# V in two scaled fp16 parts, and the second layer norm's scale and shift on GpSimd

### What is the reference?

```python
h = jnp.maximum(_layernorm(x), 0.0)
# graph layer
top1 = jnp.argmax(h.mean(axis=1) @ router_w + router_b, axis=-1)
out = adj @ (h @ expert_w[top1])
mean, var = per-expert mean and variance of out over its graphs and nodes
x = x + relu((out - mean[top1]) * rsqrt(var[top1] + 1e-5) * gamma[top1] + beta[top1])
# attention
h = jnp.maximum(_layernorm(x), 0.0)
q, k, v = split_heads(h @ Wq.T), split_heads(h @ Wk.T), split_heads(h @ Wv.T)
a = q @ k.T * D ** -0.5 + (adj + adj)
p = softmax(where(any(a != 0), a, -inf)); p = where(isnan(p), 0, p)
x = x + (p @ v) @ Wo.T
```

### Which lines change?

V is multiplied by a scale computed on the chip (from the sum of squares of V's weights) and kept as two fp16 parts, the first by ScalarE and the second by VectorE; the inverse scale is applied where the softmax scales are copied. The product with P takes two matmuls where it took three. GpSimd applies the second layer norm's scale and shift to x1; the relu stays in the copy of the transposed tile. At the start, the first graph's first product waits for the high parts of the experts alone, and one low part in four is made by GpSimd. Between the phases the sums of 31 graphs are made ahead of the last one's, two graphs' scale and shift are made in phase one and the other 30 graphs' in phase two, and the first y is shared by GpSimd and ScalarE. (`graph_sums` and `expert_sums` hold the former lines, by slices of graphs.)

```diff
-VW = 3 * HD
+VW = 2 * HD
+V_TOP = 2.0 ** 15
...
+        kept_onehot = kept[:, 480:480 + E * B].rearrange("p (e b) -> p e b", e=E)
+        eab = kept[:, 480 + E * B:480 + E * B + 2 * E * KT].rearrange("p (s e k) -> p s e k", s=2, e=E)
+        def apply_bn_to(dve, bs, then):
+            count = bs.stop - bs.start
+            pv = kept[:, 0:E * KT * count].rearrange("p (b k e) -> p b k e", b=count, k=KT)
+            for s in range(2):
+                then(dve.tensor_tensor(pv, kept_onehot[:, :, bs].rearrange("p e b -> p b e").unsqueeze(2).to_broadcast([P, count, KT, E]),
+                                       eab[:, s].rearrange("p e k -> p k e").unsqueeze(1).to_broadcast([P, count, KT, E]), ALU.mult))
+                then(dve.tensor_reduce(bn_apply[:, s, bs], pv, AX_X, ALU.add))
...
-                sp.wait_ge(expert_lo_ready, KT * E)
+                sp.wait_ge(expert_lo_dve, (KT - 1) * E)
+                sp.wait_ge(expert_lo_pool, E)
...
+                def expert_low(e):
+                    k = KT * (e + 1) - 1
+                    pool.wait_ge(expert_hi_ready, k + 1)
+                    pool.tensor_tensor(expert_lo[:, k], raw_w[:, k], expert_hi[:, k].bitcast(F32),
+                                       ALU.subtract).then_inc(expert_lo_pool, 1)
                 normaliser(0, 0)
+                expert_low(0)
                 normaliser(0, 1)
+                for e in range(1, E):
+                    expert_low(e)
                 split_adj(0, 0)
                 split_adj(0, 1)
...
+                pool.wait_ge(wv_square_taken, 1)
+                pool.tensor_tensor(v_scale[:, 0:1], wv_square[:, 2:3], neg_half[:, 0:1], ALU.pow).then_inc(v_scale_ready, 1)
...
+                act.wait_ge(attn_hi_ready, 3 * KT)
+                act.wait_ge(ht_in_psum, B)
+                for n in range(2):
+                    if n == 1:
+                        act.wait_ge(wv_square_ready, 1)
+                    act.activation(h[:, 1], attn_hi[:, 2 * KT + HALF * n:2 * KT + HALF * (n + 1)].bitcast(F32), ACT.Square,
+                                   accum_out=wv_square[:, n:n + 1]).then_inc(wv_square_ready, 1)
...
+                            graph_sums(slice(0, B - 1), B - 1)
+                            return
...
+                def last_graph():
+                    dve.wait_ge(out_t_ready, B)
+                    for k in range(KT):
+                        op = dve.bn_stats(out_moments[:, B - 1, k], out_t[:, 1, k])
+                    op.then_inc(out_moments_ready, 1)
+                    graph_sums(slice(B - 1, B), B)
+                    expert_sums()
+                    for s in range(2):
+                        then(dve.tensor_tensor(emean[:, s], esum[:, s], ecount.unsqueeze(2).to_broadcast([P, E, KT]), ALU.mult))
+                    then(dve.tensor_tensor(etmp, emean[:, 0], emean[:, 0], ALU.mult))
+                    then(dve.tensor_tensor(evar, emean[:, 1], etmp, ALU.subtract))
+                    dve.tensor_scalar(evar, evar, BN_EPS, None, ALU.add).then_inc(bn_var_ready, 1)
+                    then(dve.tensor_copy(kept_onehot, onehot))
+                    dve.wait_ge(wv_square_in_psum, 1)
+                    dve.tensor_scalar(wv_square[:, 2:3], ps_ht[:, 0, 0:1], -2.02 * D / V_TOP ** 2, 1e-36, ALU.mult, ALU.max).then_inc(wv_square_taken, 1)
+                    dve.wait_ge(bn_inv_step, 1)
+                    then(dve.tensor_tensor(eab[:, 0], einv, bn_gb[:, 0], ALU.mult))
+                    then(dve.tensor_tensor(etmp, emean[:, 0], eab[:, 0], ALU.mult))
+                    then(dve.tensor_tensor(eab[:, 1], bn_gb[:, 1], etmp, ALU.subtract))
+                    apply_bn_to(dve, slice(0, 2), then)
+                    dve.wait_ge(v_scale_ready, 1)
+                    dve.reciprocal(v_scale[:, 1:2], v_scale[:, 0:1])
                 pair(0, False)
                 with hinted(dve, 1, PAIRS - 1) as i:
...
-                for s in range(2):
-                    pv = pick.rearrange("p e k b -> p (e k b)").rearrange("p (b k e) -> p b k e", b=B, k=KT)
-                    then(dve.tensor_tensor(pv, onehot.rearrange("p e b -> p b e").unsqueeze(2).to_broadcast([P, B, KT, E]),
-                                           eab[:, s].rearrange("p e k -> p k e").unsqueeze(1).to_broadcast([P, B, KT, E]), ALU.mult))
-                    then(dve.tensor_reduce(bn_apply[:, s], pv, AX_X, ALU.add))
+                last_graph()
...
-                    for n, (s, m) in enumerate(HILO):
+                    first = isinstance(b, int) and b == 0
+                    for n, (s, m) in enumerate((HILO[0], HILO[2], HILO[1]) if first else HILO):
                         if (s, m) == (1, 0):
                             pe.wait_ge(ht_lo_ready, KT // HALF * (b + 1))
+                        if first and t == 0 and m == 1:
+                            pe.wait_ge(expert_lo_dve, (KT - 1) * E)
+                            pe.wait_ge(expert_lo_pool, E)
                         for k in range(KT):
...
-                pe.wait_ge(expert_lo_ready, KT * E)
+                pe.wait_ge(expert_hi_ready, KT * E)
...
+                pe.wait_ge(wv_square_ready, 2)
+                pe.wait_ge(ht_lo_ready, KT // HALF * B)
+                for n in range(2):
+                    op = pe.matmul(ps_ht[:, 0, 0:1], wv_square[:, n:n + 1].to_broadcast([P, P]), neg_half[:, 0:1],
+                                   start=(n == 0), stop=(n == 1))
+                op.then_inc(wv_square_in_psum, 1)
...
-ACT_AT = {"n0": -802, "n1": -793, "h0": -728, "h1": -707, "qk0": -565, "v0": -491, "v1": -352, "qk1": -157, "qk2":
-    -118, "qk3": 703, "W0": 956, "W1": 1589, "O0": 999, "O1": 1138, "O2": 1822, "O3": 1892}
+ACT_AT = {"h0": -728, "h1": -707, "qk0": -565, "v0": -491, "v1": -352, "qk1": -157, "qk2": -118, "qk3": 703, "W0":
+    956, "W1": 1589, "O0": 999, "O1": 1138, "O2": 1822, "O3": 1892}
...
-    v = sb("v", [P, 2, NT, H, VW], BF16)
+    v = sb("v", [P, 2, NT, H, VW], F16)
...
-            for k in range(KT):
+            for k in range(HALF if isinstance(i, int) and b == 0 else KT):
...
-        def split_v(i, u, t):
-            n = NT * (2 * i + u) + t + 1
-            rest = v_rest[:, t].rearrange("p (h d) -> p h d", h=H)
-            wait_alone(pool, v_rest_ready, n)
-            pool.tensor_copy(v[:, u, t, :, HD:2 * HD], rest).then_inc(v2_ready, 1)
-            pool.wait_ge(v2_ready, n)
-            pool.tensor_tensor(v[:, u, t, :, 2 * HD:3 * HD], rest, v[:, u, t, :, HD:2 * HD],
-                               ALU.subtract).then_inc(v3_ready, 1)
+            if not isinstance(b, int) or b > 0:
+                wait_alone(pool, h2t_in_psum, 2 * b)
+            wait_alone(pool, ln_ready, n + 1)
+            pool.tensor_scalar(h2[:, t], x1[:, u, t], ln_scale[:, t:t + 1], ln_shift[:, t:t + 1], ALU.mult, ALU.add
+                               ).then_inc(h2_ready[t], 1)
...
+        pool.wait_ge(bn_rest_step, 4)
...
-        def normalise(i, u, t):
-            b = 2 * i + u
-            wait_past(act, h2t_in_psum, 2 * b)
-            act.wait_ge(ln_ready, NT * b + t + 1)
-            act.activation(h2[:, t], x1[:, u, t], ACT.Relu, bias=ln_shift[:, t:t + 1], scale=ln_scale[:, t:t + 1]
-                           ).then_inc(h2_ready[t], 1)
...
-            act.activation(v[:, u, t, :, 0:HD], ps_g[:, t].rearrange("p (h d) -> p h d", h=H), ACT.Copy).then_inc(v1_ready, 1)
+            act.activation(v[:, u, t, :, 0:HD], ps_g[:, t].rearrange("p (h d) -> p h d", h=H), ACT.Copy,
+                           scale=v_scale[:, 0:1]).then_inc(v1_ready, 1)
...
-            act.activation(ot_raw[:, half], ps_r[:], ACT.Copy).then_inc(scale_copied, 1)
+            act.activation(ot_raw[:, half], ps_r[:], ACT.Copy, scale=v_scale[:, 1:2]).then_inc(scale_copied, 1)
...
+        act.wait_ge(scale_shift_ready, 1)
+        act.wait_ge(landed[0], 32)
+        for k in range(HALF, KT):
+            act.activation(y[:, k], y[:, k], ACT.Identity, bias=scale_shift[:, 1, k:k + 1],
+                           scale=scale_shift[:, 0, k:k + 1]).then_inc(first_y_ready, 1)
...
-        def v_remainder(i, u, t):
+        def v_low(i, u, t):
             dve.wait_ge(v1_ready, NT * (2 * i + u) + t + 1)
-            dve.tensor_tensor(v_rest[:, t].rearrange("p (h d) -> p h d", h=H), ps_g[:, t].rearrange("p (h d) -> p h d", h=H),
-                              v[:, u, t, :, 0:HD], ALU.subtract).then_inc(v_rest_ready, 1)
+            dve.scalar_tensor_tensor(out=v[:, u, t, :, HD:VW], in0=ps_g[:, t].rearrange("p (h d) -> p h d", h=H),
+                                     scalar=v_scale[:, 0:1], in1=v[:, u, t, :, 0:HD],
+                                     op0=ALU.mult, op1=ALU.subtract).then_inc(v_lo_ready, 1)
...
+        apply_bn_to(dve, slice(2, B), then)
...
             if t == 0:
+                if isinstance(i, int) and b == 0:
+                    pe.wait_ge(first_y_ready, HALF)
                 pe.wait_ge(y_ready, b + 1)
...
-                pe.wait_ge(v_rest_ready, NT * b + t)
```

(80 more changed lines are left out.)

### Where does the old version spend its time?

How to read it: one execution, slowest core, us unless ns; L and a number is a source line. 1 busy time by engine, 2 the same in 40 slices (tenths; PEclk the granted TensorE clock), 3 DMA queues, 4 the chain that set the end, 5 groups by cost and what they waited for, 6 DMA issues and landing times. The chain is left out here.

```text
span 1588.0 us, 53967 instructions
## 1 busy us (share of the span) xinstructions
PE 1475.4 (93%) x16642; PEld 1271.4 (80%) x16642; DVE 1266.9 (80%) x4209; ACT 1229.2 (77%) x3633; POOL 1118.7 (70%) x1387
## 2 busy tenths in 40 slices
PE   3999999993899999999999999999999999999985
PEld 2888888883788888888888888888888888888874
DVE  5555555554888898989989998989898899989884
ACT  4555555541888889988899998989888899989884
POOL 3333443432788888888888888888888888888864
PEclk9999999996999999999999999999999999999998
DMA  5443334422689877777777877777877777777876
GB/s 186 146 144 135 131 133 144 145 93 80 121 158 169 155 165 165 167 165 178 168 154 164 169 167 160 159 167 165 166 170 176 159 159 168 167 167 155 167 115 122
DMA packets 599204, 243.99 MB, mean 154 GB/s; under 512 B 545906, under 2 KB 562290, under 8 KB 599154
## 3 DMA queue, kind: packets, MB, share of 16 engines
q1 hardware_dynamic: 599154, 243.38, 67.9%
HBM read 75.52 MB, written 33.55 MB: 69 GB/s over the span
## 5 line engine op out<-in xcount | busy, mean ns | idle before, releaser
L849 POOL TENSOR_TENSOR prob<-prob 128x512 f16<-128x512 f32 x512 | 594.8, 1170 | 106.3 <-ACT prob L937 95.8
L929 ACT ACTIVATE prob<-a,least 128x256 f32<-128x256 f32 x1024 | 507.9, 499 | 2.6 <-POOL prob L849 1.6
L1018 DVE CUSTOM_DVE_ANT_0 a<-ps_s,bias 128x256 f32<-128x256 f32 x1024 | 375.0, 419 | 55.1 <-PE ps_s L1150 44.5
L1120 PE MATMUL ps_g<-h2t,attn_hi 128*128 128x256 f32 x2048 | 337.2, 287 | 3.0 <-DVE out_t L1006 2.3
L1026 DVE TENSOR_REDUCE nonzero<-a 128x2 f32<-128x512 f32 x512 | 336.9, 679 | 0.0
L937 ACT ACTIVATE prob<-prob 128x512 f16<-128x512 f32 x512 | 314.9, 622 | 7.5 <-DMA pt<-prob 4.6
L1120 PEld LDWEIGHTS ps_g<-h2t,attn_hi 128*128 128x128 f32 x2048 | 284.1, 190 | 13.5 <-DVE result L1050 7.3
L1169 PE MATMUL ps_o<-pt,v 128*32 128x256 f16 x6144 | 181.8, 274 | 31.3 <-POOL v L840 28.6
L1120 PE MATMUL ps_g<-h2t,attn_lo 128*128 128x256 f32 x1024 | 206.9, 284 | 0.0
L1169 PEld LDWEIGHTS ps_o<-pt,v 128*32 128x32 bf16 x6144 | 160.6, 97 | 45.8 <-issue 33.7
L929 ACT ACTIVATION_READ_ACCUMULATOR prob<-a,least 128x1 f32 x1024 | 194.4, 190 | 0.0
(11 more groups left out here) (109 smaller groups left out, 2594.2 us busy)
## 6 DMA issues: line engine op xcount, KB each, us to landing
x_in<-in_x SPq DMA_DIRECT2D x32, 512.0 KB, 4.3
out_t_scratch<-out_t SPq DMA_DIRECT2D x32, 512.0 KB, 3.0
h<-in_x SPq DMA_DIRECT2D x32, 512.0 KB, 4.8
out_t<-out_t_scratch SPq DMA_DIRECT2D x32, 512.0 KB, 3.9
out<-result SPq DMA_DIRECT2D x64, 256.0 KB, 2.3
adj_t_in<-in_adj_t SPq DMA_DIRECT2D x32, 256.0 KB, 3.3
adj_in<-in_adj SPq DMA_DIRECT2D x32, 256.0 KB, 4.9
pt<-prob SPq DMA_TRANSPOSE x512, 3.3
```

The lines of the kernel that those rows point to most:

```text
L849: pool.tensor_tensor(prob16[:, h % 4, 1], prob[:, h % PROBS], prob16[:, h % 4, 0], ALU.subtract).then_inc(p_lo_ready, 1)
L929: op = act.activation(prob[:, h % PROBS, t], a[:, h % AS, t], ACT.Exp, bias=least[:, h % AS, t:t + 1], scale=-1.0, accum_out=row_sum[:, u, ...
L1018: op = dve.tensor_tensor_reduce(a[:, h % AS, t], ps_s[:, h % QUAD, t], bias[:, u, t], -1.0, BIG, ALU.add, ALU.min, least[:, h % AS, t:t + 1])
L1120: op = pe.matmul(ps_g[:, QK_BANK[t], w * N:(w + 1) * N], (attn_hi, attn_lo)[s][:, w * KT + k, t * P:(t + 1) * P], h2t[:, m, k], start=((s, ...
```

### How fast was the old version?

| what | before |
|---|---|
| time, median of 3 runs | 1591.73 us (1590.79 to 1592.18) |
| the profiled execution: its own time / span of the profile | 1589.76 us / 1588.0 us |
| mean granted TensorE clock | 0.984 |
| busy: PE, DVE, ACT, POOL | 1475.4, 1266.9, 1229.2, 1118.7 us |
| POOL, y times scale plus shift (L820), 128x256 | 556 ns each |
| POOL, cast of V's remainder (L838), 128x512 | 613 ns each |
| ACT, the last eight expert tiles' high parts (L332) | 8 in 4.25 us from 19.28 us |
| PE, first matmul with an expert (L549) | 27.73 us |

### Faster or slower?

The kernel now needs 1.3% less time.

The changed kernel takes 1571.64 us, median of 4 runs (1570.18 to 1572.83), against 1591.77 us (1590.79 to 1592.18): 20.1 us less, a ratio of 0.9874 with a 95% interval of 0.9858 to 0.9889. The profiled execution took 1570.18 us, its span 1568.4 us.

A forecast was written before the change was run, and what follows sets the result against it. TensorE was taken to pace phase two (about 35.4 of 36.5 us a graph), with the chain to h2 limiting the gain. 1591.7 - 37 (31 graphs) - 8 (start and between phases) = about 1547 us, range 1518 to 1577.

The forecast's parts named there:

- only the second PV pair's 0.9 us is free of the chain to h2: Phase two, each graph: the second PV pair's 0.9 us saving lies outside the way from the second y transpose to h2.
- the first pair's 0.9 us and the 0.8 us wait turn into waiting: Phase two: TensorE finishes the first PV pair earlier, reaches the h2 transposes almost 2 us early and waits there.
- 1.2 us a graph are won, 37 us over 31 graphs: Phase two: the second PV pair's 0.9 us plus VectorE stalling less, taken as 1.2 us a graph, 37 us in all.
- 8 us are won between the phases and at the start: 5 us off TensorE's 19.49 us idle between the phases, 3 us off the start by beginning on high expert parts alone.
- h2 comes 0.4 us later from GpSimd: Phase two: with GpSimd applying scale and shift, in operations of about 1.1 us, h2 arrives some 0.4 us later.
- the way to slower by GpSimd's queue: h2 work in GpSimd's queue delays probability splits and P transposes; 1 us a graph net, about 1610; slower given 0.04.
- Two sums beside the forecast: TensorE as sole limit: 84 us off, to about 1503; 1 us a graph slower net of savings: about 1610.

### Why was the prediction partly right and too large?

The cause of the measured 20 us (1591.8 to 1571.6): the change takes 1.7 us of busy time a graph off TensorE (35.40 to 33.73 us) and the 0.8 us wait for GpSimd's part of V. But the frame, from one graph's h2 transposes to the next's, shrank only by 0.80 us (36.48 to 35.68), since other ways through it, by which h2 and the transposed P arrive, end within a few tenths of a microsecond of TensorE's own. And TensorE's new idle time let its clock fall: with useless matmuls in that idle time the changed kernel took 1560.5 us, 11.1 us less.

- **That only the second PV pair's 0.9 us is free of the chain to h2, and the first pair's 0.9 us and the 0.8 us wait turn into waiting.** (A pair is the product of P and V for eight of the 16 heads.) Right in its mechanism. From the second y transposes to the h2 transposes, the stretch with the first pair, it takes 6.0 us in the mean and took 5.9; the rest of the frame, with the second pair, went from 30.6 to 29.7 us, 0.9 us less. With the low product of the second pair issued twice, so that this pair alone has as much work as before, the frame was 36.46 us, that of the kernel before, so the first pair's cut alone is worth nothing. With the low product of heads 0 to 3 issued four times in place of once, 1.3 us more of busy time a frame, the frame stayed at 35.68 us. The wait stands one step earlier than forecast: before heads 4 to 7, 1.84 us for the transposed P, and not before the h2 transposes; but h2 was ready just 0.06 us before that half of the pair had ended.

This is the changed kernel's chain of waits in one frame (start us, us, what). It runs from the h2 transposes through TensorE to the scores, then VectorE, ScalarE's exponentials and high parts, GpSimd's low part, the DMA transpose, and back into PV and the next h2 transposes:

```profile
924.34 1.06 PE ps_g L1176 x8
...
936.44 5.64 PE ps_g L1189 x48
...
942.52 0.94 PE ps_s L1219 x21
...
946.15 0.41 DVE k L1059
...
948.17 0.35 DVE ot_raw L1104
...
952.46 1.08 ACT prob L984 x4
953.54 0.53 ACT prob L992
954.27 1.15 POOL prob L911
955.50 3.16 DMA pt<-prob
958.80 1.06 PE ps_o L1238 x32
959.95 1.06 PE ps_g L1176 x8
```

And this is the end of the frame before it, in the same view. It closes by the other way, through VectorE's residual and statistics and GpSimd's h2. The chain of waits takes now one, now the other:

```profile
920.12 0.70 DVE x L1033
920.85 0.70 DVE partials L1040
...
922.40 0.54 POOL ln_scale L896
...
923.42 0.78 POOL h L902
924.34 1.06 PE ps_g L1176 x8
```

- **That 1.2 us a graph are won, 37 us over 31 graphs.** This is the step that failed most. It added 0.3 us for VectorE stalling less to the 0.9 of the second pair. Measured is 0.80 us in an undisturbed frame, 25 us over 31 instead of 37: the 0.9 us of the second pair, less the 0.1 us by which the stretch to h2 grew, and nothing from VectorE. VectorE did not keep its work, as was assumed: it rose from 32.9 to 33.5 us a frame, chiefly since a small product of 128x16, once a frame beside a GpSimd operation, took 0.90 us instead of 0.18. Relieving VectorE would not have given the 0.3 us easily either: with its work cut by 7.8 us a frame the frame fell only by 0.37 us, to 35.31, with the issue and landing of the P transposes in the chain of waits instead.
- **Left out: the clock.** No term of the sum asked what TensorE's new idle time does to its clock. Five of the 25 middle frames were granted 0.95 to 0.98 of full speed and were 6.0 us too long together, and the end of the kernel, at 0.84 instead of 0.89, was 2.0 us longer than before. With the wait filled by useless matmuls no middle frame ran below full clock and the kernel took 1560.5 us, 11.1 us less than the changed kernel although it does more work. In one of the five frames TensorE was busy for 0.39 us of the 2 us around the wait, went on, and was granted 0.50 from about 1.4 us later, for 3.4 us. The Trainium skill, "TensorE: Matmul & The Clock Gate", Part 1, states that a monitor sets TensorE's clock to one of two rates by how busy the engine has recently been; the trace agrees in that the fall came behind the wait and that filling the wait removed it, but 20 of the 25 frames have the same wait and kept 1.00.
- **That 8 us are won between the phases and at the start.** It was 5.6: 2.6 us at the start, where 3 had been estimated (still so at the end of phase one, 355.29 to 352.69 us for the last graph's aggregation) and 3.0 us between the phases, where 5 had been estimated. TensorE idled 19.5 us there before; now it is 3.3 us before the small product of the squared weights and 12.6 after it.
- **That h2 comes 0.4 us later from GpSimd, and the way to slower by GpSimd's queue.** Both were of no weight. GpSimd's operation took 0.77 us where 1.1 had been estimated, and h2 was complete 5.85 us after the start of the second y transposes in the frame looked at, against 5.74 before, so it came 0.1 us later and not 0.4. With ScalarE applying the norm again the kernel took 1569.2 us and the frame 35.56 us. The move gives nothing either: the 1.6 us a graph that ScalarE no longer works, it waits for VectorE (41.5 us in 25 graphs).
- **Two sums beside the forecast are off.** 84 us off 1591.7 leave 1507.7, and 1500 with the 8 us of the start and the phases, not 1503. One microsecond a graph slower is 1615 with these 8 us and 1623 without, not 1610. Neither number enters the 1547.

The profiled executions close the account. The change won 19.6 us between them where 45 had been forecast. Of the 25.4 us that are missing, 12.4 are 0.4 us in each of 31 frames, 2.4 the start and the stretch between the phases, 6.0 the low clock in the middle frames, and 2.0 the end of the kernel; some 2.7 lie in the first five frames and the last, which gained 2.1 us together instead of 4.8, three of them at a clock of 0.97 to 0.98. That the time still lay inside the stated range is owed to the width of the range: 20 us were gained where 45 had been forecast.

Two explanations of what holds the frame fell. VectorE's queue alone does not (0.37 us for 7.8 us of its work). Nor do the ways to h2 and to P through VectorE and ScalarE alone: with the second tile's statistics and row sums left out and the search for zero rows cut to 16 columns, in both kernels, the change was worth 23.9 us (1569.7 to 1545.8 us) and not 50 to 75, and TensorE still waited for P. SyncE's row of P transposes stands in the chain of waits of that kernel, but no run shortened it, so what holds the frame there stays open.

### What carries over to other kernels?

Where the busiest engine's queue has idle time in it, however little, ask in which part of the frame the saved work lies: follow the chain around one frame, and count only savings between the last wait that the engine itself ends and the point where others wait for it. Work taken off TensorE in front of a wait was worth nothing here, and cost some of TensorE's clock: look at the granted clock of the frames after, and if it dips, compare with a kernel that fills the wait. When one way is shortened, expect the next after a few tenths of a microsecond if the order has been packed as tightly on all engines as here.

### What did the runs show of the hardware?

- A wait for P of 1.7 to 1.9 us a frame was enough to bring TensorE to its lower level in some frames and not in others: five of the middle 25 of the changed kernel, five of 25 with ScalarE applying the norm, none of 25 with the wait filled down to about 0.5 us. With the low product of the second PV pair issued twice, TensorE waited 1.0 us for P and 0.9 us for h2 right behind it, and four of 25 frames had it. In the frame looked at the fall to 0.50 came about 1.4 us after the wait had ended and lasted 3.4 us; most frames with it were about 1.5 us longer. In the two changed kernels with a shorter search for zero rows (frames of 35.31 and 34.98 us, waits of 1.7 and 1.5 us) the middle 25 frames had none, so the length of the wait alone does not decide.
- A product of 128x16 on VectorE with both inputs in SBUF took 0.90 us instead of 0.18 when it began during GpSimd's subtraction of 1.16 us: in the changed kernel one that began at 960.06 us ended at 960.96, GpSimd's operation, begun at 959.77, at 960.93. Before the change, in the frames looked at, it began when GpSimd's operation had ended or was within 0.02 us of its end (174 to 178 ns from 500 to 1400 us). The Trainium skill, "GPSIMD Engine Reference", Key points, states that GpSimd shares its SBUF interfaces with VectorE and contends with VectorE instructions that have two SBUF inputs; the trace agrees.
- A second part of V written by VectorE in fp16 with a multiplication took 745 ns where the plain subtraction into fp32 before took 683. ScalarE's copy of V with a scale from a tile, into fp16, took 671 ns where the copy without, into bf16, took 585; its copy of the softmax scales, fp32 in both kernels, took 683 ns with the scale and 593 without.
